# A graph network's prologue: counts and clears before the norm, x loaded as 96+1+1 rows, memberships moved into the first layer

**Trace summary.** How to read it: one execution, slowest core, us unless ns; L and a number is a source line. 1 busy time by engine, 2 the same in 40 slices (tenths; PEclk the granted TensorE clock), 3 DMA queues, 4 the chain that set the end, 5 groups by cost and what they waited for, 6 DMA issues and landing times. The chain is left out here.

```text
span 8732.8 us, 182944 instructions
## 1 busy us (share of the span) xinstructions
PE 6488.0 (74%) x46408; PEld 4529.9 (52%) x46408; DVE 5855.0 (67%) x21317; ACT 4877.5 (56%) x20807; POOL 6278.0 (72%) x6493
## 2 busy tenths in 40 slices
PE   3666666677677677677657888888888888888887
PEld 2333333334344444444445666666666666666666
DVE  6444444456667667677666777777777777777777
ACT  3666666666666666666403555555555555555555
POOL 3777777777777777777604777777777777777776
PEclk6666666667767767677668888888888888888888
DMA  4333333345555655555462222222222222222222
GB/s 150 108 105 106 101 101 106 101 127 146 156 147 148 178 154 144 144 155 141 120 148 54 44 44 44 44 44 43 42 44 44 44 44 44 44 44 43 42 44 47
DMA packets 990210, 791.18 MB, mean 91 GB/s; under 512 B 615705, under 2 KB 889226, under 8 KB 982966
## 3 DMA queue, kind: packets, MB, share of 16 engines
q1 hardware_dynamic: 580528, 502.87, 22.5%
q0 software_dynamic: 209152, 149.21, 7.7%
q10 hardware_dynamic: 200442, 138.01, 5.3%
HBM read 460.04 MB, written 331.50 MB: 91 GB/s over the span
## 5 line engine op out<-in xcount | busy, mean ns | idle before, releaser
L1182 POOL DMA_INDIRECT hs<-h_tab,idx_sb x3232 | 3065.1, 948 | 1313.4 <-issue 929.7
L879 POOL DMA_INDIRECT binned<-load_b,where x3232 | 3182.1, 985 | 1028.8 <-issue 948.9
L1226 PE MATMUL paths_ps<-w_sb,hid_sb 65*128 65x256 f32 x6472 | 1772.1, 422 | 608.4 <-DVE parts L1316 594.0
L1236 PE MATMUL acc_ps<-parts,onehot 128*128 128x248 f32 x6464 | 1799.8, 431 | 66.0 <-DVE parts L1316 65.6
L1226 PEld LDWEIGHTS paths_ps<-w_sb,hid_sb 65*128 65x128 f32 x6472 | 1302.6, 208 | 1009.7 <-DVE parts L1316 814.4
L1197 ACT ACTIVATE scaled<-hs,sh_sb 128x32 f32<-128x32 f32 x3232 | 773.5, 310 | 1817.5 <-DMA hs<-h_tab,idx_sb 1771.7
L1236 PEld LDWEIGHTS acc_ps<-parts,onehot 128*128 128x128 f32 x6464 | 1445.2, 224 | 314.5 <-DVE parts L1316 94.6
L633 PEld LDWEIGHTS rank_ps<-in_bin,ones_b 128*128 128x128 bf16 x2424 | 237.5, 115 | 1830.7 <-DVE in_bin L833 1294.2
L633 PE MATMUL rank_ps<-in_bin,ones_b 128*128 128x294 bf16 (+2 forms) x2424 | 446.7, 307 | 958.8 <-DVE in_bin L833 958.5
L1299 DVE TENSOR_TENSOR prod<-paths_ps,scaled 128x256 f32<-128x256 f32 x2424 | 878.6, 418 | 317.1 <-ACT scaled L1197 316.5
L1204 ACT ACTIVATE dist<-iota_row,delta 128x128 f32<-128x128 f32 x3232 | 1020.1, 386 | 0.0
(11 more groups left out here) (181 smaller groups left out, 9053.9 us busy)
## 6 DMA issues: line engine op xcount, KB each, us to landing
hid_sb<-hidden SPq DMA_DIRECT2D x406, 256.0 KB
dig_sb<-digits SPq DMA_DIRECT2D x202, 512.0 KB
hidden<-hid ACTq DMA_DIRECT2D x202, 512.0 KB
feed<-binned SPq DMA_DIRECT2D x94, 800.0 KB
binned<-load_b,where POOLq DMA_INDIRECT x3232
hs<-h_tab,idx_sb POOLq DMA_INDIRECT x3232, 2.3
binned<-zeros SPq DMA_DIRECT2D x41, 800.0 KB
binned<-zeros SPq DMA_DIRECT2D x27, 1075.0 KB
```

Source lines behind the costliest of these rows:

```text
L879: pool.indirect_dma_start(binned, bass.IndirectOffsetOnAxis(ap=where[:, c, t:t + 1], axis=0), load_b[:, c, t, :], None).then_inc(sent[c], 16)
L1182: pool.indirect_dma_start(hs[:, s, t, :], None, h2_tab, bass.IndirectOffsetOnAxis(ap=idx_sb[:, s, t:t + 1], axis=0)).then_inc(got[c], 16)
L1226: last = nc.tensor.matmul(paths_ps[:, c % 2, t, :], hid_sb[:, s, e:e + P], w3_sb[:], start=True, stop=True)
L1236: last = nc.tensor.matmul(acc_ps[:, s, 0:RC], onehot[:, c % 2, t, :], parts[:, c % 2, t, :], start=(q == 0 and t == 0), stop=(q == CH - 1 ...
```

**Timings so far.**

| what | value |
|---|---|
| median of 3 runs | 8737.13 us (8734.9 to 8737.38) |
| the profiled execution: time, span | 8734.63 us, 8732.8 us |
| busy share PE, DVE, ACT, POOL | 74%, 67%, 56%, 72% |
| end of the histogram on PE (46.01 + 1.75) | 47.76 us |
| centring of x on DVE: sum, scale, subtract | 4.42, 0.23, 4.42 us |
| count chain on DVE, first to last operation | 78.81 to 87.99 us |
| square on ACT; its sum on DVE | 3.62; 4.41 us |
| reciprocal; scaled and clipped on DVE | 0.95; 4.42 us |
| first, second part on ACT; rest, third part on DVE | 3.85, 3.85; 4.56, 4.55 us |
| maximum, minimum of the dst offsets on DVE | 3.51, 3.51 us |
| digits: the and on DVE, the cast on ACT | 1.83, 2.88 us |
| memberships on DVE | 123.25 to 132.72 us |
| store of the result: issue; DMA from 8726 to 8730 us | 8725.54 us; 402 GB/s |

**Computes.**

```python
h = jnp.maximum(_layernorm(x, axis=-1), 0.0)
# layer 0: out[row] += w * (h[col] - h[row]), row = src, col = dst
x = x + _L0_gnn_ref(h, edge_weight, edge_index)
h = jnp.maximum(_layernorm(x, axis=-1), 0.0)
# layer 1: MLP of 8 radial features -> 256 weights per edge, tensor product with h[src], summed by dst
x = x + _L1_gnn_ref(h, edge_index, edge_attr_4, edge_attr_8, 12500, W1, b1, W2, b2, W3, b3, Ws, Wv)
return x
```

**Patch.**

- x is loaded as three transfers, of 96, 1 and 1 rows, where it was 97 and 1; the first does not wait for the zeroing of x's last rows, which moves from VectorE to GpSimd.
- VectorE centres x behind the counts and the clear addresses. The edge check takes maximum and minimum of dst per group first and subtracts the group's first dst from these.
- The store of `h1_tab` is issued ahead of that of the digits; the third part is made last on VectorE.
- `of_bin` is made in the first layer's block, by VectorE, at the start of the second span; TensorE waits for it where it combines.
- The result is copied as 128 equal runs instead of 125.

```diff
@@ -138,6 +138,8 @@
         chunks_used = sb(whole, "chunks_used", [1, 1], i32)
         base_slot = sb(whole, "base_slot", [P, Q, RM])
         of_bin = sb(whole, "of_bin", [P, KT, RM])
+        first_of = sb(whole, "first_of", [P, Q, RM + 1])
+        chunk_no = sb(whole, "chunk_no", [P, KT])
         iota_b = sb(whole, "iota_b", [P, P], bf16)
         strict_b = sb(whole, "strict_b", [P, P], bf16)
         rest_b = sb(whole, "rest_b", [P, P], bf16)
@@ -210,16 +212,12 @@
             chunks_i = sb(prep, "chunks_i", [P, Q], i32)
             last_of = sb(prep, "last_of", [P, 4])
             chunks_w = sb(prep, "chunks_w", [P, Q, P])
-            first_of = sb(prep, "first_of", [P, Q, RM + 1])
-            chunk_no = sb(prep, "chunk_no", [P, KT])
-            before = sb(prep, "before", [P, RM])
-            other = sb(prep, "other", [P, RM])
             clear_f = sb(prep, "clear_f", [P, SLOTS // HALF_ROWS])
             clear_i = sb(prep, "clear_i", [P, SLOTS // HALF_ROWS], i32)
             first_i = sb(prep, "first_i", [1, G], i32)
             first_f = sb(prep, "first_f", [1, G])
             dst_i = sb(prep, "dst_i", [P, G, TILES], i32)
-            off = dst_i[:].bitcast(f32)
+            span_of = sb(prep, "span_of", [P, 2, G])
             ext = sb(prep, "ext", [P, 2])
             bad = sb(prep, "bad", [P, 1])
             sel = sb(prep, "sel", [P, 5])
@@ -239,15 +237,18 @@
             count_ps = pb(prep, "count_ps", [P, 512])
             start_ps = pb(prep, "start_ps", [P, 512])
             W_LOADS = 4 * 2 + 2 + 4 * 4
+            X_ROWS = (NP - 1) // 32 * 32
 
             block = prep.enter_context(nc.Block("prepare"))
 
             @block.sync
             def _(sp):
                 sp.dma_start(src_all[:], src_col[:, 0:CE]).then_inc(bins_in, 16)
+                sp.dma_start(x_sb[0:X_ROWS, :, :].rearrange("p c f -> p (c f)"),
+                             x[0:X_ROWS * C, :].rearrange("(p c) f -> p (c f)", p=X_ROWS)).then_inc(x_in, 16)
                 sp.wait_ge(x_clear, 1)
-                sp.dma_start(x_sb[0:NP - 1, :, :].rearrange("p c f -> p (c f)"),
-                             x[0:(NP - 1) * C, :].rearrange("(p c) f -> p (c f)", p=NP - 1)).then_inc(x_in, 16)
+                sp.dma_start(x_sb[X_ROWS:NP - 1, :, :].rearrange("p c f -> p (c f)"),
+                             x[X_ROWS * C:(NP - 1) * C, :].rearrange("(p c) f -> p (c f)", p=NP - 1 - X_ROWS)).then_inc(x_in, 16)
                 sp.dma_start(x_sb[NP - 1:NP, 0:N - (NP - 1) * C, :].rearrange("p c f -> p (c f)"),
                              x[(NP - 1) * C:N, :].rearrange("(p c) f -> p (c f)", p=1)).then_inc(x_in, 16)
                 sp.dma_start(dst_i[:].rearrange("p g t -> p (g t)"), dst_col[:, 0:G * TILES]).then_inc(idx_in, 16)
@@ -255,11 +256,11 @@
                              allow_slow_non_contiguous=True).then_inc(idx_in, 16)
                 sp.dma_start(row_i[:], dst_row.rearrange("(p c) -> p c", p=P)).then_inc(rows_in, 16)
 
-                sp.wait_ge(split, 1)
-                sp.dma_start(digits.rearrange("a (p c) -> (a p) c", p=P), digit_b).then_inc(sp_out, 16)
                 sp.wait_ge(part_ready, PARTS)
                 sp.dma_start(h1_tab[0:NP * C, :].rearrange("(p c) f -> p (c f)", p=NP),
                              h1_b.rearrange("p c k f -> p (c k f)")).then_inc(sp_out, 16)
+                sp.wait_ge(split, 1)
+                sp.dma_start(digits.rearrange("a (p c) -> (a p) c", p=P), digit_b).then_inc(sp_out, 16)
                 sp.wait_ge(base_ready, 4)
                 sp.dma_start(base_f.rearrange("a (r g) -> (a r) g", g=BW * 2),
                              base_sb[0:RM, :, :].rearrange("p g k -> p (g k)")).then_inc(sp_out, 16)
@@ -275,6 +276,10 @@
                 nc.gpsimd.memset(ones[:], 1.0).then_inc(cleared, 1)
                 nc.gpsimd.memset(eps_col[:], EPS).then_inc(cleared, 1)
                 nc.gpsimd.iota(row8_i[:], pattern=[[1, P // LB], [0, LB]], base=0, channel_multiplier=0).then_inc(iota_done, 1)
+                pool.wait_ge(iota_done, 3)
+                pool.wait_ge(cleared, 5)
+                nc.gpsimd.memset(x_sb[X_ROWS:NP, :, :], 0.0).then_inc(x_clear, 1)
+                pool.wait_ge(x_clear, 1)
                 nc.gpsimd.memset(zeros[:], 0.0).then_inc(zero_ready, 1)
                 pool.wait_ge(zero_ready, 1)
                 pool.wait_ge(clear_ready, 1)
@@ -314,13 +319,13 @@
                 act.wait_ge(var_ready, 1)
                 nc.scalar.activation(std[:], mean[:], ACT.Sqrt, scale=1.0 / F, bias=eps_col[0:NP, :]).then_inc(std_ready, 1)
 
-                act.wait_ge(digits_seen, 1)
-                nc.scalar.activation(digit_b, row_i[:], ACT.Copy).then_inc(split, 1)
-
                 act.wait_ge(h1_ready, 1)
                 nc.scalar.activation(h1_b[:, :, 0, :], h1_sb[:], ACT.Copy).then_inc(part_ready, 1)
                 act.wait_ge(rest_ready, 1)
                 nc.scalar.activation(h1_b[:, :, 1, :], rest, ACT.Copy).then_inc(part_ready, 1)
+
+                act.wait_ge(digits_seen, 1)
+                nc.scalar.activation(digit_b, row_i[:], ACT.Copy).then_inc(split, 1)
 
                 act.wait_ge(zero_ready, 1)
                 act.dma_start(h1_tab[NP * C:NT, :].rearrange("(p c) f -> p (c f)", p=4),
@@ -363,7 +368,6 @@
 
             @block.vector
             def _(dve):
-                nc.vector.memset(x_sb[(NP - 1) // 32 * 32:NP, :, :], 0.0).then_inc(x_clear, 1)
                 dve.wait_ge(iota_done, 3)
                 nc.vector.tensor_copy(iota_row[:], iota_i[:, 0:P])
                 nc.vector.tensor_copy(iota_b[:], iota_i[:, 0:P])
@@ -398,11 +402,8 @@
                     last.then_inc(hist_ready, 1)
 
                 nc.vector.memset(h1_sb[:, :, F:FW], 1.0)
-                dve.wait_ge(x_in, 32)
-                center(dve, x_sb[:], mean[:], xc, centered)
                 dve.wait_ge(idx_in, 32)
                 nc.vector.tensor_copy(first_f[:], first_i[:]).then_inc(first_ready, 1)
-
                 dve.wait_ge(hist_free, len(pieces))
                 for k in range(Q):
                     last = nc.vector.tensor_tensor(folded[:, k], hist_ps[:, k * LB * LB:(k + 1) * LB * LB].rearrange("p (u t) -> p u t", t=LB),
@@ -436,27 +437,26 @@
                 then(dve, nc.vector.tensor_scalar(clear_f[:], iota_row[:, 0:SLOTS // HALF_ROWS], last_of[:, 0:1], None, ALU.add))
                 nc.vector.tensor_copy(clear_i[:], clear_f[:]).then_inc(clear_ready, 1)
 
+                dve.wait_ge(x_in, 48)
+                center(dve, x_sb[:], mean[:], xc, centered)
+                nc.vector.tensor_reduce(span_of[:, 0, :], dst_i[:], axis=AX, op=ALU.max)
+                dve.wait_ge(squared, 1)
+                nc.vector.tensor_reduce(mean[:], sq, axis=AX, op=ALU.add).then_inc(var_ready, 1)
                 dve.wait_ge(rows_in, 16)
                 nc.vector.tensor_single_scalar(row_i[:], row_i[:], P - 1, op=ALU.bitwise_and).then_inc(digits_seen, 1)
-                dve.wait_ge(squared, 1)
-                nc.vector.tensor_reduce(mean[:], sq, axis=AX, op=ALU.add).then_inc(var_ready, 1)
                 dve.wait_ge(std_ready, 1)
                 normalise(dve, std[:], xc, h1_sb[:, :, 0:F], h1_ready)
-
+                then(dve, nc.vector.tensor_reduce(span_of[:, 1, :], dst_i[:], axis=AX, op=ALU.min))
                 dve.wait_ge(first_seen, 1)
-                then(dve, nc.vector.tensor_tensor(off[:], dst_i[:], first_ps[:, 0:G].unsqueeze(2).to_broadcast([P, G, TILES]),
-                                                  ALU.subtract))
-
                 dve.wait_ge(part_ready, 1)
                 nc.vector.tensor_tensor(rest, h1_sb[:], h1_b[:, :, 0, :], ALU.subtract).then_inc(rest_ready, 1)
-                nc.vector.tensor_reduce(ext[:, 0:1], off[:].rearrange("p g t -> p (g t)"), axis=AX, op=ALU.max)
-                then(dve, nc.vector.tensor_reduce(ext[:, 1:2], off[:].rearrange("p g t -> p (g t)"), axis=AX, op=ALU.min))
+                then(dve, nc.vector.tensor_tensor(span_of[:], span_of[:], first_ps[:, 0:G].unsqueeze(1).to_broadcast([P, 2, G]), ALU.subtract))
+                nc.vector.tensor_reduce(ext[:, 0:1], span_of[:, 0, :], axis=AX, op=ALU.max)
+                then(dve, nc.vector.tensor_reduce(ext[:, 1:2], span_of[:, 1, :], axis=AX, op=ALU.min))
                 nc.vector.tensor_scalar(ext[:, 0:1], ext[:, 0:1], float(P - 1), None, ALU.is_gt)
                 then(dve, nc.vector.tensor_scalar(ext[:, 1:2], ext[:, 1:2], 0.0, None, ALU.is_lt))
                 nc.vector.tensor_tensor(bad[:], ext[:, 0:1], ext[:, 1:2], ALU.add).then_inc(bad_ready, 1)
 
-                dve.wait_ge(part_ready, 2)
-                nc.vector.tensor_tensor(h1_b[:, :, 2, :], rest, h1_b[:, :, 1, :], ALU.subtract).then_inc(part_ready, 1)
                 dve.wait_ge(bad_seen, 1)
 
                 then(dve, nc.vector.tensor_scalar(sel[:, 0:1], bad_ps[:, 0:1], 1.0, None, ALU.min))
@@ -485,18 +485,8 @@
                 nc.vector.tensor_copy(w3_sb[:, m2:2 * m2], w3_raw[:, 0:m2])
```

(39 more changed lines are left out.)

**Estimate beforehand.** The prologue was taken as bound first by VectorE's wait for x, then by the DMA's backlog of clears and stores. Shrinking it from 142 to 113 us gave 8737 - 29 = 8708 us; predicted 8709, range 8701 to 8720.

**Effect.** The edit hardly moved the run time (-0.21%).

| | before | after |
|---|---|---|
| median, 20 runs each | 8737.25 us (8733.94 to 8751.22) | 8721.2 us (8709.59 to 8725.62) |
| profiled execution: time, span | 8734.63, 8732.8 us | 8720.59, 8718.8 us |
| ratio of the times, 95% interval | | 0.9979 (0.9973 to 0.9985) |

What follows compares the result with a forecast made beforehand.

Steps and rivals of the forecast that it cites:

- 97 rows sit on one DMA engine and hold VectorE up; x lands within 15 us after the change: Prologue, load of x: 97 rows of 16 KB seem on one DMA engine; VectorE's 23.40 us idle wait was to go.
- The counts come late because the centring stands ahead of them: Prologue, VectorE: centring ahead of the counts delays chunk addresses to 88 us; clears were to start at 57 instead.
- The histogram ends at 47.8 us as now: Prologue: the histogram's end was to stay at 47.8 us, followed by the count chain of 9.2 us.
- The clears are through by about 93 us and the store of h1, issued at 101, ends with those behind it at 113: End of prologue: h1's store issued at 101 instead of 120 us, onto an idle DMA; prologue shrinks by 29 us.
- The memberships are hidden: Moved behind the first span in the first layer, their 9.5 us of VectorE should be absorbed by the full ring of eight buffers.
- The result's store brings nothing: End of kernel: the result store already runs near 400 GB/s, so no gain was counted for it.
- Nothing behind the prologue changes: Layers after the prologue: the sum counted no gain or loss there, only the prologue's 29 us.

**Why the prediction was right in direction and too large in size.**

The forecast was 8709 us, a gain of 28 (the terms add up to 8708); measured were 8721.2 us, 16 less than before. That is just outside the range that ended at 8720; by the ratio, 0.9979 of the 8737.13 us that the forecast started from, it is 8718.8, just inside. The main cause of the gain is the load of x. As 97 rows its packets of 16 KB ran one at a time until 68.7 us and held the loads behind them in the same queue; as 96+1+1 rows the packets end at 14.3 us. That, together with the counts put ahead of the centring, lets the clearing of the table start 30 us earlier (22 us with the new load and the old order), and the prologue ends 23.9 us earlier (118.5 instead of 142.4 us). In the later runs the kernel before (with two tables moved) ended its prologue at 142.5 us. The change with x loaded as 97 + 1 rows again ended it at 144.0 us, so without the load nothing of the gain is left; with the centring ahead of the counts again it was 127.3 us, with the whole change 117.6. The new load alone was not run: the shorter edge check and the order of the stores stood in all three, and what they add to the 15 us from 142.5 to 127.3 is not separated. The Trainium skill, "DMA: Bandwidth & Descriptors", section "Why a DMA increments its semaphore by 16 and not by 1", says that such a copy is spread over the largest number of engines, at most 16, that divides the count of rows; 97 is prime, so one engine, and 96 gives 16. By that rule, the trace agrees: 97 packets of 0.63 us each are 61 us, which is how long x took (6.9 to 68.7 us). No two of them overlap, and 8 of the 128 packets of the load behind x, a sixteenth, did not start before x was done.

Step by step:

- *97 rows sit on one DMA engine and hold VectorE up; x lands within 15 us after the change.* Right: its packets end at 14.3 us.
- *The counts come late because the centring stands ahead of them.* Half right. With the new order but the old load VectorE waited 27.76 us for the groups' first destinations, which stand behind x in the queue, and the clears started at 85.9 us. The order pays only once the queue is free; then it is worth 9.7 us.
- *The histogram ends at 47.8 us as now.* Missed by 1.6 us (49.3). The zeroing of x's last rows moved to GpSimd, and while GpSimd's two fills ran, VectorE's first operations stood still: a cast of 0.23 us took 3.62 and two comparisons of 0.28 us took 1.86 and 1.72, all ending within 0.15 us of a fill's end. VectorE lost more by waiting than it had spent on the fill (3.47 us).
- *The clears are through by about 93 us and the store of h1, issued at 101, ends with those behind it at 113.* This is the step that failed by size. The issue was right (101.26), but the clears, whose first packet starts at 60.9 us and not at 57, took 44 us for 13.1 MB where the forecast had 36, and ended at 105.0 us. So the store did not meet an idle DMA, and the prologue ended 17.2 us behind the store's issue instead of 12, at 118.5 us and not at 113. These 5.5 us are a part of the 12 us by which the gain fell short; the rest lies behind the prologue (last step). Four of the 16 clears took 4.5 to 5.8 us on GpSimd instead of 0.95, three of them across a VectorE operation with two large tensor inputs, and the DMA got 289 GB/s in the first 31 us where the backlog before ran at 371. This cause of the clears' length is read from the trace and was not tested by a run of its own. Nor does it explain all: only the last 3.7 us of the clears fall behind the store's issue, and from 113 to 118 us the DMA share is 0.19, so the store's own drain was longer than forecast too. The 12 us for it on an idle DMA no run shows; with the same 3.7 to 3.8 us of clears behind the issue the wait was 16.1 to 17.9 us in four later profiles. I had taken the rate of the backlog before for the clears alone, though moving them beside more of VectorE's long operations changed who holds whom.
- *The memberships are hidden.* Right: GpSimd sent a message each 1.26 us all through them. But they were as well hidden where they were: with them back in the prologue VectorE was done with them at 112.2 us and waited 8.5 us more for the stores, and the kernel took 8731.88 us where the change beside it took 8731.37.
- *The result's store brings nothing.* Right: 6.9 us both times.
- *Nothing behind the prologue changes.* In the profiled execution the second layer took 8.4 us more (4057.1 instead of 4048.7 us between first and last gather). With the tiles of that layer moved in the kernel before, the layer took 4049.1 us there (the whole 8758.28 against 8759.67 us), and a second profile of the change showed 4049.5 us. So it is no fixed price of the change, and most likely scatter between executions: the first layer alone ranged from 4169.6 to 4190.5 us in the six later profiles. What stays open is how much of it lies in the median: in the 20 runs the medians differ by 16.0 us, less than the prologue's 23.9, in the later runs by 27.0 (8758.36 to 8731.37, seven runs spread over 21 us). The intervals of the two ratios, 0.9973 to 0.9985 and 0.9962 to 0.9985, both hold the gain of 24 us or come within 0.5 us of it, and I cannot say why the 20 runs lie at its edge.

**What to carry to other kernels.**

Look at the number of rows of every large load: one prime number of partitions can put a transfer on one DMA engine and hold up everything behind it in its queue, and here splitting off a row cured it. Before reordering work behind a late load, look at what else waits in that queue, since the order alone may be worth nothing. When a backlog of indirect DMAs is moved in time, ask which long two-input VectorE operations it will now run beside.

**What the runs showed of the hardware that was not expected.**

- GpSimd and VectorE held each other up both ways. VectorE's cast and comparisons waited for GpSimd's fills (3.62 instead of 0.23 us, 1.86 instead of 0.28), and GpSimd's clears waited for VectorE's two-input operations (5.00, 5.02 and 4.50 us instead of 0.95), while VectorE's reductions of one tensor (the sum at 58.15 and the maximum at 67.27 us) let them pass.
- The Trainium skill, "SBUF — State Buffer", section "SBUF: two separate sides", calls the port pair that these two engines share "an exclusive lock, not a bandwidth split", which a VectorE operation takes in a mode that uses two ports or, against a GpSimd operation that reads SBUF, with two inputs in SBUF. The trace agrees in the rows just named. The fourth long clear began beside a one-input sum at 72.24 us and ended 0.8 us behind the digits' and; why it did not pass the sum no run here shows.
- The same program's length differs from one set of runs to another, by a cause that no run here shows: the kernel before took 8737 us in the first and 8759 in the later ones. Between its two profiles (the later one with two tables moved) the prologue is alike (142.41 and 142.45 us) and so is the second layer (4048.7 and 4049.1 us); the first layer has 14 us of the difference (4166.3 and 4180.3 us) and the part between the layers 6 us (329.8 and 336.2 us).
